# The last three low rows of a wavelet stage: 32 images a step, padded to 128 weight rows, in column halves

**Trace summary.** One profiled execution on the slowest core, in us unless ns is written; L12 is line 12 of the kernel. 1 busy time (PEld: TensorE's weight loads), 2 busy tenths in 40 slices (PEclk: granted clock), 3 DMA queues, 4 the chain that ended last, 5 costly groups with the idle time before them and its releaser, 6 DMA issues.

```text
span 2199.8 us, 105776 instructions
## 1 busy us (share of the span) xinstructions
PE 1908.7 (87%) x42144; PEld 1622.4 (74%) x42144; DVE 1816.3 (83%) x1991; ACT 1478.4 (67%) x2490; POOL 1216.5 (55%) x911
## 2 busy tenths in 40 slices
PE   7999999999999878888888888888888885857774
PEld 6999999999999866666666666666666663835543
DVE  4888888888888858999999999999999995048775
ACT  3666666666666557788888887888878874036554
POOL 1222222222222238999999999999999995013221
PEclk9999999999999989999999999999999998568777
DMA  4777788878778677776767767777677778359998
GB/s 128 228 236 234 233 237 237 237 236 235 235 235 237 177 264 262 236 243 229 237 232 243 238 229 237 237 239 234 233 238 242 229 278 290 108 133 300 287 286 266
DMA packets 321816, 515.59 MB, mean 234 GB/s; under 512 B 18810, under 2 KB 220538, under 8 KB 303866
## 3 DMA queue, kind: packets, MB, share of 16 engines
q1 hardware_dynamic: 284624, 478.15, 70.1%
q10 hardware_dynamic: 37146, 36.77, 5.0%
HBM read 333.01 MB, written 179.38 MB: 233 GB/s over the span
## 4 chain that ended last, share of the span: by engine, by line
PE 48%; issue 16%; DVE 11%; DMA 8%; ACT 7%; DVEq 5%; SPq 4%; ACTq 1%; POOL 1%; POOLq 0%
PE banks L986 19%; PE banks L1000 9%; PE banks L1041 6%; PE banks L1060 6%; DVEq L826 4%; DMA out<-arena 4%; DVE arena L826 4%; PE banks L1080 4%; DVE banks L826 3%; ACT arena L666 3%; ACT rmix L640 3%; DMA arena<-x 2%; PE banks L1149 2%; SPq L471 2%; DVE arena L795 1%
## 5 line engine op out<-in xcount | busy, mean ns | idle before, releaser
L514 POOL TENSOR_TENSOR arena<-arena 128x1024 f32<-128x1024 f32 x254 | 484.1, 1906 | 84.8 <-DVE arena L858 84.8
L517 POOL TENSOR_TENSOR arena<-arena 128x1024 f32<-128x1024 f32 x254 | 494.6, 1947 | 19.9
L986 PE MATMUL banks<-arena 128*64 128x134 f32 (+1 forms) x8192 | 491.2, 277 | 8.6 <-ACT arena L593 6.2
L500 POOL TENSOR_TENSOR arena<-arena 128x518 f32<-128x518 f32 x128 | 165.4, 1292 | 559.7 <-DVE arena L795 559.7
L986 PEld LDWEIGHTS banks<-arena 128*64 128x64 f32 x8192 | 463.9, 136 | 10.0 <-issue 9.6
L795 DVE RECIPROCAL arena<-arena 128x518 f32<-128x518 f32 (+1 forms) x136 | 448.2, 3296 | 4.7
L826 DVE SCALAR_TENSOR_TENSOR banks<-arena,banks 128x512 f32<-128x512 f32 x512 | 360.2, 748 | 88.2 <-PE banks L1080 87.6
L593 ACT ACTIVATE arena<-banks 128x512 f32<-128x512 f32 x512 | 265.0, 602 | 211.0 <-PE banks L986 203.2
L1041 PE MATMUL banks<-rmix,arena 128*128 128x256 f32 x1048 | 264.2, 395 | 118.8 <-ACT rmix L640 116.7
L826 DVE SCALAR_TENSOR_TENSOR arena<-arena,banks 128x512 f32<-128x512 f32 x512 | 346.4, 718 | 0.0
L672 ACT ACTIVATE arena<-arena 128x1024 f32<-128x1024 f32 x256 | 269.1, 1051 | 93.2 <-DVE arena L826 93.0
(11 more groups left out here) (84 smaller groups left out, 1967.1 us busy)
## 6 DMA issues: line engine op xcount, KB each, us to landing
arena<-x SPq DMA_DIRECT2D x256, 1024.0 KB, 6.0
out<-arena SPq DMA_DIRECT2D x128, 510.0 KB
out<-arena SPq DMA_DIRECT2D x128, 385.5 KB, 3.5
low_scratch<-arena ACTq DMA_DIRECT2D x128, 259.0 KB, 3.1
arena<-low_scratch SPq DMA_DIRECT2D x127, 259.0 KB, 3.7
out<-arena SPq DMA_DIRECT2D x128, 129.0 KB, 7.3
arena<-w_modes SPq DMA_DIRECT2D x5, 2560.0 KB, 16.4
f_scratch<-arena SPq DMA_DIRECT2D x256, 40.0 KB
```

Source lines behind the costliest of these rows:

```text
L514: pool.tensor_tensor(v, v, spread(rstd[s][:, 16 * g:16 * g + 16], [(1, 16), (0, C)]), ALU.mult).then_inc(vn_done, 1)
L517: pool.tensor_tensor(by_channel, by_channel, spread(lnq, [(2, C // 2), (0, 16), (1, 2)]), ALU.add).then_inc(vb_done, 1)
L986: last = pe.matmul(o[64 * e:64 * e + 64, :, 64 * m:64 * m + w], xs[s][:, m, at:at + 64], dwt_h[:, m, :, 0:w], start=(m == 0), stop=(m == C ...
```

**Old kernel.**

| | before |
|---|---|
| time, median of 3 runs | 2198.79 us (2198.17 to 2202.03) |
| profiled execution, its own time | 2201.55 us |
| its span in the trace | 2199.8 us |
| mean granted TensorE clock | 0.942 of full speed |
| TensorE matmul busy | 1908.7 us (87%) |
| VectorE busy | 1816.3 us (83%) |
| ScalarE busy | 1478.4 us (67%) |
| GpSimd busy | 1216.5 us (55%) |
| first copy of the image loop (ScalarE, L593) | starts at 48.24 us |

**Computes.**

```python
aW, dW = _dwt_last(x)                 # along the width: 512 -> 259, low and high band
_, u_LH = _dwt_axis(aW, -2)           # high band along the height
u_HL, _ = _dwt_axis(dW, -2)           # low band along the height
gm = jnp.sqrt(u_LH ** 2 + u_HL ** 2 + 1e-08)
g = 1.0 / (1.0 + gm ** 2 / _K ** 2)
u_k = x + up(g * u_LH) + up(g * u_HL) # resized from 259 x 259 to 512 x 512
# then: channel mix, layer norm over channels, relu, and a second layer
# (a 20 x 20-mode Hartley spectrum times weights, synthesis, blur, mask)
```

**Patch.** A step has 32 images instead of 16, and there are four steps. Its images come in two loads of 16, each onto 96 partitions of a tile of its own; partitions 96 to 127 of the tiles are zeroed once by VectorE, and the block-diagonal matrix gets 32 rows of zeros. The first stage has 16 matmuls: for each 128 columns of the image, two parts of 16 images and two halves of 64 weight columns, each with 128 weight rows and 96 data columns, written to two PSUM banks. ScalarE's copy takes both banks. The second stage has eight matmuls, now with 96 weight columns, and what follows works on 96 partitions instead of 48.

```diff
-NRG = NIMG // RG
+NRG = NIMG // (2 * RG)
+REMS = 2 * RG * REM
@@ constants
-    out = dict(dwt_h=dwt_h, dwt_w=dwt_w, dwt_rem=rem.reshape(6 * RG, 2 * RG * REM), up_w=up_w, up_h=up_h,
+    out = dict(dwt_h=dwt_h, dwt_w=dwt_w, dwt_rem=np.concatenate([rem.reshape(6 * RG, -1), np.zeros((128 - 6 * RG, 2 * RG * REM))]), up_w=up_w, up_h=up_h,
@@ tiles
-        xrem = [carve(N) for _ in range(2)]
-        zrem = [carve(CH, 2, RG * REM) for _ in range(2)]
+        xrem = [[carve(N) for _ in range(2)] for _ in range(2)]
+        zrem = [carve(CH, 2, 2, RG * REM) for _ in range(2)]
@@ sync
-            load_const(sp_, dwt_rem[0:6 * RG], k["dwt_rem"], dwt_in)
+            load_const(sp_, dwt_rem, k["dwt_rem"], dwt_in)
             for g in range(NRG):
                 if g >= 2:
                     sp_.wait_ge(r_z, g - 1)
-                sp_.dma_start(xrem[g % 2][0:6 * RG, :], x[RG * g:RG * g + RG, N - 6:N, :]).then_inc(r_in[g % 2], 16)
+                for part in range(2):
+                    n = RG * (2 * g + part)
+                    sp_.dma_start(xrem[g % 2][part][0:6 * RG, :], x[n:n + RG, N - 6:N, :]).then_inc(r_in[g % 2], 16)
                 if g == 0:
                     load_const(sp_, dwt_w, k["dwt_w"], dwt_in)
                     load_const(sp_, dwt_h, k["dwt_h"], dwt_in)
@@ scalar
-                    act.activation(zrem[s].rearrange("p m f n -> p (m f n)"), psum[:, s, 0:CH * 96], ACT.Copy).then_inc(r_zc, 1)
+                    act.activation(zrem[s].rearrange("p (k m) f q n -> p k (m f q n)", k=2), psum[:, 2 * s:2 * s + 2, 0:CH * REMS], ACT.Copy).then_inc(r_zc, 1)
@@ scalar, vector, gpsimd: squares, gate, product and stores
-                    act.activation(hl[s][0:48, 0, :], psum[0:48, 6 + s, 0:LOW], ACT.Copy).then_inc(r_sq, 1)
+                    act.activation(hl[s][0:REMS, 0, :], psum[0:REMS, 6 + s, 0:LOW], ACT.Copy).then_inc(r_sq, 1)
...
-                    dst = low_dram[RG * n:RG * n + RG, :, :]
-                    act.dma_start(dst[:, MAIN:LOW, :], low[s][0:48, 0, :]).then_inc(r_out[s], 16)
+                    dst = low_dram[2 * RG * n:2 * RG * n + 2 * RG, :, :]
+                    act.dma_start(dst[:, MAIN:LOW, :], low[s][0:REMS, 0, :]).then_inc(r_out[s], 16)
@@ vector
+            for s in range(2):
+                for part in range(2):
+                    dve.memset(xrem[s][part][6 * RG:128, :], 0.0).then_inc(r_pad, 1)
@@ tensor
             pe.wait_ge(dwt_in, 16 * 3)
+            pe.wait_ge(r_pad, 4)
...
-                    pe.wait_ge(r_in[s], 16 * (g // 2 + 1))
+                    pe.wait_ge(r_in[s], 32 * (g // 2 + 1))
...
                     for m in range(CH):
-                        last = pe.matmul(psum[:, s, 96 * m:96 * m + 96], xrem[s][0:6 * RG, 128 * m:128 * m + 128],
-                                         dwt_rem[0:6 * RG, :, :].rearrange("p f n -> p (f n)"), start=True, stop=True)
+                        z = psum[:, 2 * s + m // 2, 2 * REMS * (m % 2):2 * REMS * (m % 2) + 2 * REMS].rearrange("p (f q n) -> p f q n", f=2, q=2)
+                        for part in range(2):
+                            for e in range(2):
+                                at = 128 * m + 64 * e
+                                last = pe.matmul(z[64 * e:64 * e + 64, :, part, :], xrem[s][part][:, at:at + 64],
+                                                 dwt_rem[:, :, :], start=True, stop=True)
...
-                            last = pe.matmul(psum[0:48, 4 + 2 * f + s, 64 * m:64 * m + BAND], zrem[s][:, m, 1 - f, :],
+                            last = pe.matmul(psum[0:REMS, 4 + 2 * f + s, 64 * m:64 * m + BAND], zrem[s][:, m, 1 - f, :, :].rearrange("p q n -> p (q n)"),
                                              dwt_w[:, m, f, :], start=(m == 0), stop=(m == CH - 1), skip_group_check=True)
```

More of the change, by code:

```diff
@@ L262, in build @@
         r_in = [sem(f"r_in{i}") for i in range(2)]
+        r_pad = sem("r_pad")
         r_z = sem("r_z")
@@ L493, in _ @@
                     pool.wait_ge(r_out[s], 48 * (g // 2))
-                pool.tensor_tensor(low[s][0:48, 0, :], num[s][0:48, 0, :], rec[s][0:48, 0, :], ALU.mult).then_inc(r_low, 1)
+                pool.tensor_tensor(low[s][0:REMS, 0, :], num[s][0:REMS, 0, :], rec[s][0:REMS, 0, :], ALU.mult).then_inc(r_low, 1)
             def product(n, s, reuse):
@@ L574, in _ @@
                         act.wait_ge(r_nd, 2 * (n - 1))
-                    act.activation(hl[s][0:48, 0, :], psum[0:48, 6 + s, 0:LOW], ACT.Copy).then_inc(r_sq, 1)
-                    act.activation(sqa[s][0:48, 0, :], psum[0:48, 4 + s, 0:LOW], ACT.Square, scale=10.0).then_inc(r_sq, 1)
-                    act.activation(sqb[s][0:48, 0, :], psum[0:48, 6 + s, 0:LOW], ACT.Square, scale=10.0).then_inc(r_sq, 1)
+                    act.activation(hl[s][0:REMS, 0, :], psum[0:REMS, 6 + s, 0:LOW], ACT.Copy).then_inc(r_sq, 1)
+                    act.activation(sqa[s][0:REMS, 0, :], psum[0:REMS, 4 + s, 0:LOW], ACT.Square, scale=10.0).then_inc(r_sq, 1)
+                    act.activation(sqb[s][0:REMS, 0, :], psum[0:REMS, 6 + s, 0:LOW], ACT.Square, scale=10.0).then_inc(r_sq, 1)
                 if g >= 2:
@@ L581, in _ @@
                     act.wait_ge(r_low, n + 1)
-                    dst = low_dram[RG * n:RG * n + RG, :, :]
-                    act.dma_start(dst[:, MAIN:LOW, :], low[s][0:48, 0, :]).then_inc(r_out[s], 16)
+                    dst = low_dram[2 * RG * n:2 * RG * n + 2 * RG, :, :]
+                    act.dma_start(dst[:, MAIN:LOW, :], low[s][0:REMS, 0, :]).then_inc(r_out[s], 16)
                     for extra in range(2):
-                        act.dma_start(dst[:, LOW + extra:LOW + extra + 1, :], low[s][2:48:REM, 0:1, :]).then_inc(r_out[s], 16)
+                        act.dma_start(dst[:, LOW + extra:LOW + extra + 1, :], low[s][2:REMS:REM, 0:1, :]).then_inc(r_out[s], 16)
             def copy_z(n, s, first=False):
@@ L798, in _ @@
                 s = g % 2
-                c = lambda t: t[s][0:48, 0, :]
-                gate(g, s, psum[0:48, 4 + s, 0:LOW], c(hl), c(sqa), c(sqb), c(num), c(den), c(rec),
+                c = lambda t: t[s][0:REMS, 0, :]
+                gate(g, s, psum[0:REMS, 4 + s, 0:LOW], c(hl), c(sqa), c(sqb), c(num), c(den), c(rec),
                      r_sq, r_nd, r_rec, g, (r_low, g - 1) if g >= 2 else None)
```

**Outcome.** New time over old: 0.9934, so faster.

| | before | after |
|---|---|---|
| time, median of 5 runs each | 2202.03 us (2198.17 to 2205.70) | 2186.42 us (2184.93 to 2191.19) |
| ratio | | 0.9934, 95% interval 0.9915 to 0.9953 |
| span of the trace | 2199.8 us | 2189.4 us |
| first copy of the image loop starts | 48.24 us | 34.59 us |

The change makes the kernel 0.66% faster. The profiled execution of after was the slowest of its five (2191.19 us), so single spans mislead by a few microseconds; the timed ratio is the result, and traces are compared at landmarks.

The account below looks back on a forecast made before the run. TensorE was taken to set the pace of the steps before the image loop, in the first 48 us. Terms: -9.3 (steps) - 1.6 (ScalarE's lateness) + 0.6 (load issue) = -10.3 us; 2199 - 10 = 2189 us, range 2185 to 2194.

Parts of the forecast that it names:

- TensorE's time for the steps, waits included: Before the image loop: eight steps of 3.91 us (31.3 us) become four of 5.5 us (22 us), saving 9.3 us.
- TensorE's time a step: Each 32-image step before the image loop: 2.6 us first stage plus 2.9 us second stage, 5.5 us.
- forecast 2.6 us: First stage of a step: 32 records of 192 columns at about 81 ns each.
- forecast of 2.9 us: Second stage of a step: 16 records with 96 weight columns at an estimated 180 ns each.
- closing chain of 6.75 us: From the last squares (41.49 us) to ScalarE's first image copy (48.24 us), through VectorE, GpSimd and store issues: unchanged.
- 2.3 us that ScalarE came late: Between TensorE's turn to the first image (39.15 us) and the last squares: half the store issues, 1.6 us saved.
- One more load issue: At the kernel's start, ahead of the weights: costs about 0.6 us.
- The strongest way to the other side: Halves not overlapping (160 ns a record), second stage 245 ns: four steps 36 us, about 2203 us; slower 0.03.
- The other 2150 us: Everything after the first 48 us, from the image loop on: keeps its work.

Follow-up runs that it names:

- second set: The changed kernel unchanged, run again for a second trace: 2186.88 us against 2199.96 us before the change, ratio 0.9932.
- early work: Four matmuls of ones before TensorE's first load, added to four steps with 96 rows in column halves: 2191.71 us against 2199.96 us, ratio 0.9957.

**Why the prediction was right, and which terms were off.**

The prediction was 2189 us, 2185 to 2194; measured were 2186.42 us, and 2186.88 us in a second set. Direction, place and range were right, the gain a little small: 10.3 us forecast, 14.5 us by the ratio.

**Main cause.** The three-row stage has four steps instead of eight, and that is needed for any gain. With the new first stage but still eight steps the kernel took 2199.02 us against 2199.96 us (ratio 0.9993, 0.9977 to 1.0009), and its first image copy started at 47.99 us against 48.24 us. TensorE waited up to 3.4 us a step there for ScalarE, which does copy, squares and three store issues in program order and itself waits for the gate from VectorE and GpSimd. From ScalarE's first store to its first image copy those eight rounds took 26.9 us, and 27.6 us in the kernel before; the four rounds of the changed kernel took 12.5 and 13.6 us in its two traces. With four steps and the old first stage it took 2194.82 us against 2202.20 us (ratio 0.9971, 0.9962 to 0.9981; copy at 41.07 us). With both the ratio is 0.9934, and the copy started at 34.59 us in one trace and 37.27 us in another. So the halved step count brings about 6 us by itself, and the new first stage about 8 us more, but only together with it.

The start of the first image copy can be added up from the traces, in the forecast's own terms (rounded):

| term, us | forecast | first trace | second trace |
|---|---|---|---|
| TensorE's time for the steps, waits included | -9.3 | -13.2 | -12.8 |
| TensorE starts later | +0.6 | +1.1 | +1.8 |
| ScalarE's lateness behind TensorE | -1.6 | -2.2 | 0.0 |
| closing chain up to the copy | 0 | +0.7 | 0.0 |
| first image copy | -10.3 | -13.65 | -11.0 |

**TensorE's time a step, forecast 5.5 us.** This is the term that was off, and its inputs were wrong twice in opposite directions. It took 192 data columns where the code has 96, and for the pace 57 ns from the image loop, where TensorE's clock is at its upper level, while in this stage it was at the lower one up to 38.3 us before the change, and up to 12.95 or 22 us after it. 96 columns at the lower level cost 88 ns a record, so 2.83 us, close to the forecast 2.6 us by accident; the second stage cost 2.72 us against a forecast of 2.9 us. So 5.5 us is what a step costs at 1.2 GHz. At 2.4 GHz the same step costs 1.54 + 1.57 = 3.1 us, and the changed kernel ran its second and third step so in the first trace, and its last in the second. TensorE was done with the four steps in 17.9 us and, in the second trace, 18.4 us, waits included, not in 22 us. Four steps with halves on 96 rows, where the clock stayed at the lower level throughout, took 22.1 us, and with whole columns 24.6 us. So the halves are worth 2.5 us, the early rise of the clock some 4 us more. The prediction did not foresee that rise: that the time stayed in its range with it is partly luck.

**That the two paces are two levels of the clock,** and not a price of the padding, is shown by four steps with 96 rows in halves: behind some early work for TensorE, 32 records took 1.54 us at a granted clock of 1.00 and 2.83 us at 0.50. Without that early work they took 2.83 us in all four steps and the copy started at 39.45 us, where the forecast put it (48.24 - 10.3 = 37.9 us) within 1.6 us. The changed kernel, the same work but for zero rows, was 2.2 and 4.9 us earlier in its two traces, since its clock rose earlier. Whether the zero rows bring the rise forward stays open.

**The closing chain of 6.75 us stays.** Right: from the last squares to the first copy it was 7.4 us (27.18 to 34.59 us) and 6.8 us (30.48 to 37.27 us). VectorE's, ScalarE's and GpSimd's operations on 96 partitions took what they took on 48 (VectorE's reciprocal 1.77 us, GpSimd's last product 1.23 us).

**Of the 2.3 us that ScalarE came late, 1.6 us would go.** In one trace all of it went, in the other the last squares still started 2.3 us after TensorE had turned to the images. The term lay between the two.

**One more load issue costs 0.6 us at the start.** Too small: TensorE started at 9.15 and 9.81 us instead of 8.02 us.

**The strongest way to the other side,** that column halves would not overlap with this output, did not happen: a record in halves cost 88 ns, one with whole columns 233 ns, both at the lower level, so 32 records in halves beat 16 whole ones by 0.9 us a step.

**The other 2150 us stay.** Right within the spread: 13.4 us of gain at the first product of the image loop were 13.4 us at its last. What stays open: the timed gap between old and new first stage at four steps (8 us) is larger than that at the first copy (3.8 to 6.5 us). The second trace of the changed kernel was 2.7 us behind the first at the first copy and 2.8 us ahead of it at the end of the row loop (1827.7 against 1830.5 us), so chance differences of that size may cover it; it was not settled.

**What to carry to other kernels.**

Count a stage's pace on every engine before pricing its fastest-looking cure: here 8 us less time in matmuls (22.8 instead of 31.0 us) brought nothing at eight steps, since the rounds of copies, gates and store issues on the other engines stood just behind TensorE, and fewer, wider steps cut both. A pace in ns a record must come from a stretch at the same clock level as the one to be priced, above all in a kernel's first tens of microseconds. Compare two kernels at a landmark behind the changed stage, and again at the end of the next loops.

**What the runs showed of the hardware.**

TensorE stayed at its lower clock level far into steady work. In the kernel before, the second stage took 122 ns a record from 11.7 us on, and only near 38.3 us its pace doubled, after some 30 us of work with one wait of 1.1 us. The timeline before, 36 to 50 us, has the change inside one row, 31 records in 2.99 us instead of twice 1.95 us:

```profile
36.27 2.99 PE L971 MATMUL banks<-arena 128*48 128x67 f32 x31
```

In the changed kernel (128 rows, halves) the rise came by 12.95 us and near 22 us, and in the eight-step kernel with the same form near 11 us; with whole columns and 128 rows near 29 us; with 96 rows in halves near 34 us; with 96 rows and whole columns near 38 us (the last two worked out from how long the image loop's first 64 records took, 4.58 and 5.83 us, between 3.63 us at the upper level and twice that). That the changed form brings the rise forward fits these seven traces, and that its zero rows do so fits them as well (29 against 38 us with whole columns, 11 to 22 against 34 us with halves). But the moment varies by 9 us between two executions of one kernel, the other forms have one trace each, and no run isolated it.

The level was lost again behind waits: after one of 2.38 us in the changed kernel (0.50 from about 26 to 29 us), and during one of 3.42 us in the kernel with early work, where it came back only after 21.7 us of unbroken work.

The Trainium skill, "TensorE: Matmul & The Clock Gate", section "What's actually happening", says that TensorE is at the upper level after a short first time of work, and that the moment varies from run to run. The traces agree on the second point and not on the first: 20 to 30 us of nearly gapless work stayed at the lower level.

The granted clock reads 1.00 in every trace up to the first change that it records, also where the records run at half pace: 32 records with 96 rows in halves take 2.83 us under 1.00 at the start of the kernel without early work, and 2.83 us under 0.50 in the one with it. At the start of a kernel the pace of a known instruction tells the level, the column does not.
